# The loading stage of a four-layer graph network kernel, rebuilt in its copies, banks and orders

## The diff under test

It acts on the first layer and on the head of steps 0 and 1.

- ScalarE's row sum (the degree) is taken from the pass that writes a_hi, the rounded part of the adjacency, instead of from a pass of its own; the separate passes for a_hi are gone.
- The transposed adjacency is laid in the banks so that each bank holds a piece of two row tiles by 256 columns. Bank 0 and 1 are full after the first two row tiles have come, banks 2 and 3 after the others. X's pieces are copied by ScalarE and VectorE in turns, Y's by ScalarE. X and Y use the same four banks.
- TensorE's order: X's transposes, X's aggregation, X's linear map with Y's transposes between its halves, half of Y's aggregation, fold and turn of x1, step 0; Y's second half of the aggregation and its linear map stand inside step 0. 14 of the 18 dummy matmuls are gone.
- The first norm takes relu(lin) + rt0 * x0, with rt0 the root of the degree, and an epsilon multiplied by rt0 squared, in place of relu(d0 * lin) + x0. ScalarE makes rt0 * x0 ahead; VectorE takes maximum and sum in one pass from PSUM.
- u of steps 0 and 1 is one plain fp32 product of x1 and a_raw, with the factor 2 put into its copies, in place of the three fp32r products of the split 2 * x1. The splitting passes of x1 (hn_hi, hn_lo) are gone.
- Copies and a_lo passes move between engines; the two masks stand a step later.

```diff
-        fold_banks = (b_xn, b_agg, b_agg, b_agg)
+        turn_banks = (b_r, b_z, b_xn, b_hn)
+        fold_banks = (b_z, b_agg, b_agg, b_agg)
         x_agg, x_lin, y_agg, y_lin = (b_agg, b_lin), (b_t, b_u), (b_r, b_xn), (b_z, b_hn)
-        agg_banks = {"l0": ((b_agg, b_z), (b_agg, b_u)), "att": (x_agg, y_agg), "l3": (x_agg, y_agg)}
-        lin_banks = {"l0": ((b_xn, b_hn), (b_lin, b_agg)), "att": (x_lin, y_lin), "l3": (x_lin, y_lin)}
+        agg_banks = {"l0": ((b_u, b_t), (b_agg, b_lin)), "att": (x_agg, y_agg), "l3": (x_agg, y_agg)}
+        lin_banks = {"l0": ((b_agg, b_lin), (b_xn, b_xn)), "att": (x_lin, y_lin), "l3": (x_lin, y_lin)}
         back_banks, es_bank = (x_agg, y_agg), (b_hn, b_z)
...
+        def piece(s, k):
+            return at[s][:, k % HT * HT:(k % HT + 1) * HT, k // HT * HN:(k // HT + 1) * HN]
+        def turned_piece(k):
+            return turn_banks[k][:].rearrange("p (j c) -> p j c", j=HT)
...
+            def turn_adj(s, t):
+                pe.wait_ge(a_in[s][t], 16)
+                if t == 0 and s == X:
+                    pe.wait_ge(consts_ready, 4)
+                if t % HT == 0 and s == Y:
+                    pe.wait_ge(piece_act[X], t // HT + 1)
+                    pe.wait_ge(piece_dve, t // HT + 1)
+                for j in (*(j for j in range(NT) if j != t), t):
+                    if j == t:
+                        pe.wait_ge(loop_ready[s], t + 1)
+                    src = a_loop[s][:, t, :] if j == t else a_raw[s][:, t, cols(j)]
+                    at_col = (j % HT) * HN + (t % HT) * P
+                    last = nc.tensor.transpose(turn_banks[t // HT * HT + j // HT][:, at_col:at_col + P], src, ident[:])
+                last.then_inc(turned[s], 1)
...
+            def l0_agg(s, kk):
                 for h in HALVES:
-                    linear("l0", s, h, k0, True)
+                    if s == Y:
+                        pe.wait_ge(piece_act[Y], 2 * h + kk + 1)
+                        pe.wait_ge(y0_ready[X], HT * (h + 1))
+                    elif kk == 0:
+                        pe.wait_ge(piece_act[X], h + 1)
+                    else:
+                        pe.wait_ge(piece_dve, h + 1)
+                    for t in half(kk):
+                        pe.wait_ge(xs0_ready[s], t + 1)
+                        last = nc.tensor.matmul(agg_banks["l0"][s][h][:, 0:HN], xs[s][:, t, :],
+                                                at[s][:, t, h * HN:(h + 1) * HN], start=(t == 0), stop=(t == NT - 1))
+                    if kk == 1:
+                        last.then_inc(agg_done["l0"][s], 1)
...
+                if layer == 0:
+                    for t in range(NT):
+                        pe.wait_ge(x1_ready[s], t // HT + 1)
+                        end = nc.tensor.matmul(b_u[:], x1[s][:, t, :], a_raw[s][:, t, :], start=(t == 0),
+                                               stop=(t == NT - 1))
...
-            turn_adj(X, range(NT))
-            turn_adj(Y, range(HT))
-            l0_agg(X)
-            turn_adj(Y, range(HT, NT))
-            l0_lin(X)
+            for t in range(NT):
+                turn_adj(X, t)
+            l0_agg(X, 0)
+            l0_agg(X, 1)
+            l0_lin(X, 0)
+            turn_adj(Y, 0)
+            l0_lin(X, 1)
+            for t in range(1, NT):
+                turn_adj(Y, t)
+            l0_agg(Y, 0)
             fold(0)
-            l0_agg(Y)
-            attention_vectors()
             turn(0)
-            keep_warm_early(4, b_hn)
-            step(0, after_u=[lambda: l0_lin(Y), centred_vectors],
-                 last=[lambda: first_times_wa(X), lambda: fold(1), lambda: keep_warm_early(10, b_u), lambda: turn(1),
-                       lambda: keep_warm_early(4, b_u)])
+            step(0, after_u=[lambda: l0_agg(Y, 1)], after_hn=[lambda: l0_lin(Y, 0), lambda: l0_lin(Y, 1)],
+                 after_h=[attention_vectors], after_r=[centred_vectors],
+                 last=[lambda: first_times_wa(X), lambda: fold(1), lambda: keep_warm_early(4, b_u), lambda: turn(1)])
...
-                nc.scalar.activation(att[s][:, t, :], a_raw[s][:, t, :], ACT.Copy, accum_out=deg[s][:, t:t + 1])\
+                nc.scalar.activation(a_hi[s][:, t, :], a_raw[s][:, t, :], ACT.Copy, accum_out=deg[s][:, t:t + 1])\
                     .then_inc(deg_ready[s], 1)
...
+            def at_copy(s, k):
+                act.wait_ge(turned[s], HT * (k // HT + 1))
+                nc.scalar.activation(piece(s, k), turned_piece(k), ACT.Copy).then_inc(piece_act[s], 1)
+            def x0_rooted(s, t):
+                act.wait_ge(x_in_sem[s], 16)
+                act.wait_ge(rd_ready[s], t // HT + 1)
+                nc.scalar.activation(y[s][:, t, :], x0[s][:, t, :], ACT.Copy, scale=rt0[s][:, t:t + 1])\
...
-            def l0_relu(s, h):
-                act.wait_ge(lin_done["l0"][s], h + 1)
-                for t in half(h):
-                    nc.scalar.activation(y[s][:, t, :], lin_banks["l0"][s][h][:, cols(t)], ACT.Relu,
-                                         scale=d0[s][:, t:t + 1]).then_inc(relu_ready[s], 1)
...
+                nc.scalar.activation(uT_hi[:], b_u[:], ACT.Copy, scale=2.0 if layer == 0 else 1.0).then_inc(u_hi_ready, 1)
...
+            degree(X, 0)
+            degree(X, 1)
+            at_copy(X, 0)
+            degree(X, 2)
+            degree(X, 3)
+            at_copy(X, 2)
+            degree(Y, 0)
+            x0_rooted(X, 0)
+            x0_rooted(X, 1)
+            degree(Y, 1)
+            x0_rooted(X, 2)
+            x0_rooted(X, 3)
+            degree(Y, 2)
+            degree(Y, 3)
+            for k in range(NT):
+                at_copy(Y, k)
             split_wh(0)
             split_wg(0)
...
             first_hT(X)
-            attention_vectors()
-            for t in range(HT, NT):
-                split_a(Y, t)
...
+            for t in range(NT):
+                x0_rooted(Y, t)
+            step(0, after_u=[lambda: agg_copy("l0", Y, 0), lambda: agg_copy("l0", Y, 1)], after_hb=[attention_vectors],
+                 after_r=[centred_vectors],
+                 last=[lambda: first_hT(Y), lambda: split_wh(1), lambda: first_times_wa(X), lambda: split_wg(1)])
...
+                nc.vector.scalar_tensor_tensor(deg0[s][:, ts], deg[s][:, ts], 1.0, loops[s][:, ts],
+                                               ALU.add, ALU.subtract).then_inc(deg0_ready[s], 1)
...
+            def l0_scales(s, h):
                 ts = slice(h * HT, (h + 1) * HT)
                 dve.wait_ge(root0_ready[s], h + 1)
-                m = tick(nc.vector.tensor_scalar(d0[s][:, ts], deg0[s][:, ts], DEG_EPS, None, ALU.add))
+                m = tick(nc.vector.tensor_scalar(rt0[s][:, ts], deg0[s][:, ts], DEG_EPS, None, ALU.add))
                 dve.wait_ge(dve_done, m)
-                m = tick(nc.vector.reciprocal(d0[s][:, ts], d0[s][:, ts]))
-                dve.wait_ge(dve_done, m)
+                scale_mark[s][h] = tick(nc.vector.reciprocal(d0[s][:, ts], rt0[s][:, ts]))
+                nc.vector.scalar_tensor_tensor(eps0[s][:, ts], rt0[s][:, ts], LN_EPS, rt0[s][:, ts],
+                                               ALU.mult, ALU.mult).then_inc(rd_ready[s], 1)
...
+            def l0_agg_copy(s, h):
+                dve.wait_ge(agg_done["l0"][s], h + 1)
+                nc.vector.tensor_copy(agg[s][:, h * HN:(h + 1) * HN], agg_banks["l0"][s][h][:, 0:HN])\
+                    .then_inc(agg_copied["l0"][s], 1)
...
             def l0_res(s, h):
-                dve.wait_ge(relu_ready[s], HT * (h + 1))
+                dve.wait_ge(lin_done["l0"][s], h + 1 if s == X else 2)
+                for t in half(h):
+                    dve.wait_ge(x0r_ready[s], t + 1)
+                    nc.vector.scalar_tensor_tensor(y[s][:, t, :], lin_banks["l0"][s][h][:, cols(t)], 0.0, y[s][:, t, :],
...
+            def l0_moments(s, h):
+                moments_of(s, h, in_y(s), done=y0_ready[s])
                 ts = slice(h * HT, (h + 1) * HT)
-                m = tick(nc.vector.tensor_tensor(y[s][:, ts, :], y[s][:, ts, :], x0[s][:, ts, :], ALU.add))
-                moments_of(s, h, in_y(s), (m, m))
-                variance("l0", s, h)
+                if h == 0:
+                    dve.wait_ge(rd_ready[s], 2)
+                nc.vector.tensor_tensor(ve[s][:, ts], moments[s][:, ts, 1], eps0[s][:, ts], ALU.add)\
+                    .then_inc(var_ready["l0"][s], 1)
...
+                if layer == 0:
+                    nc.vector.scalar_tensor_tensor(uT_lo[:], b_u[:], 2.0, uT_hi[:].bitcast(F32), ALU.mult,
+                                                   ALU.subtract).then_inc(u_lo_ready, 1)
...
+            at_copy(X, 1)
             degrees(X, 0)
             loop_sum(X, 2)
             loop_sum(X, 3)
+            l0_scales(X, 0)
             degrees(X, 1)
             l0_scale(X, 0)
-            at_copy(X, 2)
...
+            l0_scales(X, 1)
             l0_scale(X, 1)
-            at_copy(X, 3)
-            for t in range(NT):
```

(144 more changed lines are left out.)

90 lines of the change are left out of this document (29 added, 61 removed).

## What the kernel has to compute

```python
def _L0_gnn_ref(x, adj, kernel):
    A_hat = A * (1.0 - eye) + eye                      # diagonal set to 1
    d = 1.0 / (1e-6 + jnp.sqrt(jnp.sum(A_hat, axis=2)))
    norm = A_hat * d[:, :, None] * d[:, None, :]
    agg = jnp.einsum('bnm,bmf->bnf', norm, x)
    return jax.nn.relu(jnp.einsum('bnf,fo->bno', agg, kernel))
def _L1_gnn_ref(...):                                  # 4 GRU steps
    h = x
    for i in range(4):
        hw = jnp.einsum('bnc,cd->bnd', h, weight[i])
        m = jnp.einsum('bjn,bjd->bnd', adj, hw)        # the kernel's u is adj^T h, weight[i] folded into w_ih
        h = _gru_cell(m, h, w_ih[i], w_hh[i], b_ih[i], b_hh[i])
    return h * mask[:, :, None]
x = _layernorm(x + _L0_gnn_ref(x, adj, L0_gnn_kernel))   # eps 1e-5
x = _layernorm(x + _L1_gnn_ref(x, adj, nodemask, ...))
x = _layernorm(x + _L2_gnn_ref(x, adj, ...))           # graph attention
x = _layernorm(x + _L3_gnn_ref(x, adj, ...))           # normalised aggregation and bias
```

## Baseline

| what | before |
|---|---|
| time, median of 3 runs (lowest to highest) | 134.95 us (134.84 to 136.13) |
| the profiled execution: its time, and the span of its slowest core | 135.36 us, 133.6 us |
| TensorE busy (matmuls) | 114.2 us, 85% of the span |
| VectorE busy | 95.5 us, 71% |
| ScalarE busy | 73.9 us, 55% |
| GpSimd busy | 56.1 us, 42% |
| spans of the 8 cores | 130.6 to 133.6 us |

### Profiler output for the unedited kernel

How to read it: one execution, slowest core, us unless ns; L and a number is a source line. 1 busy time by engine, 2 the same in 40 slices (tenths; PEclk the granted TensorE clock), 3 DMA queues, 4 the chain that set the end, 5 groups by cost and what they waited for, 6 DMA issues and landing times.

```text
span 133.6 us, 1808 instructions; the slowest of 8 cores (130.6 to 133.6 us)
## 1 busy us (share of the span) xinstructions
PE 114.2 (85%) x558; PEld 93.6 (70%) x558; DVE 95.5 (71%) x278; ACT 73.9 (55%) x151; POOL 56.1 (42%) x75
## 2 busy tenths in 40 slices
PE   0552997989999999999999999999999588999900
PEld 0441886868798787878788888888868476798700
DVE  0365754852888999998494867667999878784981
ACT  3372828885438564775647666555238749212251
POOL 3160707625596623304806330210393694621431
PEclk9997579999999999999999999999999999999996
DMA  3989970000000000000000000000000000000022
GB/s 77 255 210 261 406 222 10 0 0 5 2 0 0 0 0 5 0 0 0 0 0 0 7 0 0 0 0 0 0 2 5 0 0 0 0 0 0 0 74 85
DMA packets 3753, 5.43 MB, mean 41 GB/s; under 512 B 928, under 2 KB 2080, under 8 KB 3744
## 3 DMA queue, kind: packets, MB, share of 16 engines
q1 hardware_dynamic: 3744, 5.33, 13.6%
HBM read 4.80 MB, written 0.52 MB: 40 GB/s over the span
## 4 chain that ended last, share of the span: by engine, by line
PE 65%; DVE 17%; DMA 7%; issue 3%; SPq 2%; POOL 2%; POOLq 1%; ACT 0%; DVEq 0%
DMA a_raw_y<-in_adj 7%; PE b_u L350 6%; PE b_u L352 6%; PE b_u L351 5%; PE b_agg L300 4%; PE b_t L344 3%; PE b_r L351 3%; PE b_r L352 3%; PE b_r L350 3%; PE b_z L351 2%; PE b_z L350 2%; PE b_z L352 2%; PE b_r L300 2%; DVE stats_x L729 2%; PE b_xn L300 2%
## 5 line engine op out<-in xcount | busy, mean ns | idle before, releaser
L1110 POOL TENSOR_TENSOR rstd_x<-ve_x,exps 128x2 f32<-128x2 f32 x8 | 6.2, 769 | 16.0 <-DVE ve_x L737 10.4
L1143 POOL TENSOR_TENSOR hT_lo_y<-hT_y,hT_hi_y 128x512 fp32r<-128x512 f32 x4 | 5.5, 1378 | 13.2 <-ACT hT_hi_y L576 11.9
L1110 POOL TENSOR_TENSOR rstd_y<-ve_y,exps 128x2 f32<-128x2 f32 x8 | 5.7, 716 | 11.8 <-DVE ve_y L737 6.1
L621 ACT ACTIVATE uT_hi<-b_u 128x512 fp32r<-128x512 f32 x8 | 4.8, 598 | 9.4 <-PE b_u L352 9.4
L634 ACT ACTIVATE rg<-b_r,half_b 128x512 f32<-128x512 f32 x8 | 5.5, 688 | 7.7 <-PE b_r L352 7.7
L1143 POOL TENSOR_TENSOR hT_lo_x<-hT_x,hT_hi_x 128x512 fp32r<-128x512 f32 x4 | 5.2, 1292 | 9.9 <-ACT hT_hi_x L576 7.3
L845 DVE SCALAR_TENSOR_TENSOR rg<-rg,hb 128x512 f32<-128x512 f32 x8 | 6.5, 817 | 3.5 <-ACT rg L634 3.5
L834 DVE TENSOR_TENSOR uT_lo<-b_u,uT_hi 128x512 fp32r<-128x512 f32 x8 | 5.5, 689 | 4.6 <-ACT uT_hi L621 4.6
L1135 POOL TENSOR_TENSOR wh_lo<-whht,wh_hi 128x384 fp32r<-128x384 f32 x4 | 4.7, 1170 | 8.5 <-ACT wh_hi L551 8.5
L639 ACT ACTIVATE zg<-b_z,half_b 128x512 f32<-128x512 f32 x8 | 5.5, 688 | 4.7 <-PE b_z L352 4.7
L644 ACT ACTIVATE ng<-rg,bih 128x512 f32<-128x512 f32 x8 | 5.8, 725 | 2.8 <-DVE rg L850 2.6
(11 more groups left out here) (353 smaller groups left out, 384.3 us busy)
## 6 DMA issues: line engine op xcount, KB each, us to landing
a_raw_x<-in_adj SPq DMA_DIRECT2D x4, 256.0 KB, 4.5
a_raw_y<-in_adj SPq DMA_DIRECT2D x4, 256.0 KB, 9.2
wiht<-in_wiht SPq DMA_DIRECT2D x1, 768.0 KB, 10.0
whht<-in_whht SPq DMA_DIRECT2D x1, 768.0 KB, 9.6
x_x<-in_x SPq DMA_DIRECT2D x1, 256.0 KB, 6.5
x_y<-in_x SPq DMA_DIRECT2D x1, 256.0 KB, 9.5
w1t<-in_w1t SPq DMA_DIRECT2D x1, 256.0 KB, 9.0
out<-xo_x SPq DMA_DIRECT2D x2, 128.0 KB, 2.5
```

The source lines that it names most:

```text
L1110: nc.gpsimd.tensor_tensor(rstd[s][:, ts], ve[s][:, ts], exps[:, NT:NT + HT], ALU.pow)\
L1143: nc.gpsimd.tensor_tensor(hT_lo[s][:], hT[s][:], hT_hi[s][:].bitcast(F32), ALU.subtract)\
```

## Forecast, written ahead of the run

TensorE was taken to bound the kernel from step 1 on, with a chain of latencies ahead; some 9.5 us removed there and 1.3 us added gave about 8 us less, 127.2 us, range 124.6 to 131.0 us.

## On the chip

The kernel now needs 3.1% less time.

The changed kernel takes 130.93 us (median of 4 executions, 130.58 to 131.69), the kernel before in the same comparison 134.89 us. The ratio is 0.9687, 95% interval 0.9641 to 0.9733: 3.1% faster, about 4.0 us.

The account below looks back on a forecast made before the run.

Parts of the forecast that it names:

- The aggregation waits for Y's second tile in TensorE's order and can start near 10 us: Head of kernel: X's aggregation, started at 14.37 us behind Y's second adjacency tile, can start near 10 us once pieces are copied.
- It ends 4 us later: First layer: X's aggregation, started near 10 us, ends near 14 us; x1 of X follows near 18 us, about 9 us earlier.
- The first gates of step 0 come near 24 us, held by the weights: Head of step 0: gates need weights that load until about 20 us and then their splitting, so first gates near 24 us.
- From the first gates it is about 8 us to u of step 1: Step 0 to step 1: TensorE has about 8 us of work, so step 1's u starts near 32 us, not 41.56.
- Two plain fp32 u cost 1.3 us more: Steps 0 and 1: plain fp32 u costs 3.4 us a step against 2.8 us for twelve products, adding 1.3 us.
- Sum about 8 us less: Whole kernel: some 9.5 us removed ahead of step 1's u, 1.3 us added by plain u, about 8 us less.
- The feared other side: Steps 0 and 1: without dummies TensorE's clock stays low, adding some 10 us, kernel 137 us; slower by over 1%: 0.04.

## Afterwards

### Why the prediction was right in its direction and near the edge of its range

The main cause of the gain: TensorE's order no longer holds the aggregation of graph X behind transposes of graph Y, which it doesn't need and whose second adjacency tile lands late (13.21 us on the slowest core before). On the mean of the 8 cores X's aggregation starts at 10.31 us and not at 13.59. With Y's first two tiles alone put back ahead of it in the changed kernel it starts at 12.52 us and the kernel takes 132.94 us: 2.0 of the 4.0 us gained. With that order alone in the kernel before, the time falls by 0.8% only (134.21 against 135.11 us), since VectorE's own order still has X's residual sum behind Y's row sums and passes, two of which take 2.33 us and not 0.48 beside GpSimd's a_lo passes (an a_lo pass writes the adjacency less its rounded part). The two runs together say that the order pays more with the rest of the change around it; moving the orders of all four engines in the kernel before, with its passes kept, took 138.65 us against 134.02. How the other half is shared among copies in pieces, copies moved to VectorE, the rescaled norm, the dropped passes and the dropped dummies was not measured one by one. The dummies are the open rival: before, four stood ahead of u of step 0 (0.71 us) and fourteen ahead of u of step 1 (1.74 and 0.71 us, the latter behind the turn of x1), and no run takes them out alone. In the traces all these parts show together: from X's aggregation to u of step 0 it takes 10.70 us and not 14.04, but 1.7 us of that is only half of Y's aggregation (two groups of 0.86 us) moved behind u.

The steps of the prediction:

- "The aggregation waits for Y's second tile in TensorE's order and can start near 10 us": right in its mechanism and on the mean core (10.31 us). Mis-sized for the slowest core, which sets the time: there TensorE got X's last tile at 10.34 us, X's features landed at 11.54 us, and it started at 12.08. I had read one core of one execution for what is spread over 9.30 to 12.08 us.
- "It ends 4 us later": 5.15 us on the slowest core, and 3.7 to 5.8 us on two cores that start together. The first entries run at half speed behind the waits for X's tiles (2.04 us for four, 0.86 later). With dummy matmuls in those waits the stretch from the aggregation to u is 9.35 us on the mean core and not 10.70: the term that I had left out is 1.35 us. The time did not fall with it (ratio 0.9733 against 0.9687); on the slowest core the dummies stood ahead of X's last tile from 9.56 to 11.70 us.
- "The first gates of step 0 come near 24 us, held by the weights": this is the step that failed. They come at 28.17 us, and not for the weights: hT_lo of X (the remainder part of its turned state), the last operand, is ready at 25.88 us. TensorE has work of its own without a pause from 12.08 us to there: Y's transposes and all of Y's aggregation, which my path to these gates did not count, lie on it. The late start is 2.1 us of the 4.2, the slow entries 1.7. On the two cores that had neither (starts at 9.62 and 9.30 us, entries at full speed) the first gates come at 24.05 and 24.36 us, 0.14 and 0.56 us after hT_lo is ready. So 24 us holds there, but because TensorE's own work, which was not counted, happens to be as long as the path through the weights; that is luck.
- "From the first gates it is about 8 us to u of step 1": 8.5 us. That figure holds a hidden cost. GpSimd's four a_lo passes of Y stretch VectorE's last norm of Y from 0.60 to 2.54 us and then hold up hT_lo of Y, for which TensorE waits 0.50 us. (The norm took 2.54 us in the kernel before as well, largely under TensorE's dummies.) With them moved behind hT_lo, u of step 0 to the end takes 1.03 us less: 0.3 ahead of u of step 1, the rest behind it.
- "Two plain fp32 u cost 1.3 us more": 3.43 against 2.8 us each, as priced; alone in the kernel before, the stretch from the first u to the end grew by 1.04 us, the one ahead of it shrank by 0.5, and the time did not move (ratio 0.9981, 0.9943 to 1.0019).
- "Sum about 8 us less": 4.0 us. u of step 1 starts 4.9 us earlier on the slowest core (36.54 after 41.45 us in TensorE's timeline) where I had 9.5; its own longer product and the stall on hT_lo take 1.1 us of that. Everything behind step 1's first gates is unchanged.
- The feared other side, a clock that stays down through steps 0 and 1 without the dummies, did not come: the granted clock is 1.00 in every stretch from 15 to 110 us.

### What to carry to other kernels

An in-order engine makes every later instruction wait for the input of an earlier one, so work of the stream whose data are there goes first; but look at the orders of all engines on the path, because freeing one (3.15 us here) pays only 1.35 us at the next step if another still queues behind the late data. A stretch at the start is to be read on all cores and on the slowest in particular, as the landing of inputs differs from core to core (the start that hangs on it lay between 9.30 and 12.08 us). Before a slack engine gets side work, look at what runs beside it: the a_lo passes cost nothing on GpSimd itself, but 1 us through VectorE and one late operand. Dummy work ahead of an input is in the way when the input comes before it ends: here ten entries took 2.34 us ahead of a tile that was already in.

### What the runs showed of the hardware

- Two VectorE norm passes of 128x128 fp32 took 0.60 us alone and 2.54 us beside GpSimd tensor passes of 128x512; four took 3.76 us. Two scaling passes of the same shape took 2.33 us beside them and 0.48 us without.
- In the first stage the granted clock column can't be relied on: in the changed kernel on core 6 it reads 1.00 from 12 to 14 us, where four entries take 2.04 us that take 0.86 later. The durations tell it, and with dummies the column shows the fall (0.60, 0.55) and the rise to 1.00. The row that reads wrong (PE, PEld, DVE, ACT, POOL, clock, DMA, GB/s):

```profile
12.00:14.00 2.00, 1.92 (x5) 1.59 (x6) 1.48 (x7) 0.09 (x1) 0.16 (x1) 1.00 0.98 287
```

- Transposes alone brought TensorE to speed: on core 0 of the changed kernel, which had run only transposes since 5.11 us, an entry takes 0.42 us at 7.51 us and 0.27 us at 8.13 us, and the aggregation runs at full speed nearly from its start.

```profile
7.51 0.42 PE L251 MATMUL b_hn<-ident,a_loop_x 128*128 128x128 f32 x1
...
8.13 0.27 PE L251 MATMUL b_hn<-ident,a_raw_x 128*128 128x128 f32 x1
```

The Trainium skill, TensorE: Matmul & The Clock Gate, section Part 4: PE-mode transpose, says that the full clock does not engage in transpose mode, which it does not count as busy in the same way; the measurement differs here, and decides.
